# Row statistics placed behind the maxima of the next step in cross-attention, with POOL's deviation at the head of its step

**Profiler page.** How to read it: one execution, slowest core, us unless ns; L and a number is a source line. 1 busy time by engine, 2 the same in 40 slices (tenths; PEclk the granted TensorE clock), 3 DMA queues, 4 the chain that set the end, 5 groups by cost and what they waited for, 6 DMA issues and landing times.

```text
span 570.9 us, 30637 instructions
## 1 busy us (share of the span) xinstructions
PE 485.5 (85%) x11903; PEld 397.3 (70%) x11903; DVE 375.0 (66%) x1314; ACT 336.5 (59%) x985; POOL 309.4 (54%) x413
## 2 busy tenths in 40 slices
PE   2688999999999898898898899982899999999930
PEld 2466777777766666666666676761499999999930
DVE  5456888888867356676777777766156666666626
ACT  3466677777777577777888888763134343434410
POOL 2443545544546343676777777767255555555524
PEclk9989999999999899999999999985799999999985
DMA  9211111111110000111110101111322222222139
GB/s 236 76 49 43 53 56 55 46 50 51 55 57 24 11 17 19 32 33 30 37 33 28 42 30 37 37 32 52 83 57 72 66 68 69 70 61 71 53 130 322
DMA packets 40801, 34.93 MB, mean 61 GB/s; under 512 B 6413, under 2 KB 37263, under 8 KB 40736
## 3 DMA queue, kind: packets, MB, share of 16 engines
q1 hardware_dynamic: 24752, 19.62, 11.0%
q0 software_dynamic: 4320, 8.53, 4.5%
q10 hardware_dynamic: 11664, 5.88, 4.2%
HBM read 18.58 MB, written 11.68 MB: 53 GB/s over the span
## 4 chain that ended last, share of the span: by engine, by line
PE 68%; DVE 14%; issue 10%; DMA 3%; POOL 2%; ACT 1%; DVEq 1%; ACTq 1%; SPq 0%; POOLq 0%
PE p_scores L1025 11%; PE p_probsT L533 9%; PE p_scores L416 6%; PE p_att_bank L1034 6%; PE p_att_bank L523 6%; PE p_v_bank L1034 5%; PE p_scores L461 5%; PE p_att_bank L471 3%; PE p_scores L409 3%; PE p_qk L428 2%; PE p_v_bank L486 2%; PE p_att_bank L445 2%; PE p_v_bank L502 2%; DVE xn L711 2%; DVE x L314 1%
## 5 line engine op out<-in xcount | busy, mean ns | idle before, releaser
L662 POOL TENSOR_TENSOR k_heads<-qk,consts 128x512 f32<-128x512 f32 x64 | 66.6, 1041 | 88.6 <-DVE qk L724 59.3
L1110 POOL DMA_INDIRECT expert_results<-weighted,result_at x71 | 75.5, 1064 | 70.5 <-DVE weighted L1098 45.1
L560 ACT COPY probsT<-p_probsT 128x512 f32<-128x512 f32 x128 | 75.4, 589 | 24.6 <-PE p_probsT L533 23.9
L1074 ACT ACTIVATE hidden<-p_scores 128x512 f32<-128x512 f32 x71 | 42.4, 597 | 78.9 <-PE p_scores L1025 60.5
L737 DVE TENSOR_REDUCE shift<-p_scores 128x8 bf16<-128x512 f32 (+1 forms) x128 | 73.9, 618 | 22.5 <-PE p_scores L416 21.4
L533 PE MATMUL p_probsT<-consts,probs 128*128 128x128 f32 x512 | 80.0, 280 | 0.6 <-ACT probsT L560 0.2
L566 ACT ACTIVATE probs<-p_scores 128x512 f32<-128x512 f32 x128 | 77.6, 607 | 0.8 <-PE p_scores L461 0.7
L1025 PE MATMUL p_scores<-gotT,w_now 128*128 128x128 f32 x568 | 75.7, 277 | 0.8 <-ACT gotT L1077 0.8
L874 POOL DMA_INDIRECT sent_rows<-row,slot_u x64 | 64.2, 1003 | 15.8 <-issue 14.0
L1025 PEld LDWEIGHTS p_scores<-gotT,w_now 128*128 128x128 f32 x568 | 69.7, 193 | 1.1 <-ACT gotT L1077 1.1
L619 ACT COPY values<-p_v_bank 32x128 f32<-32x128 f32 x256 | 68.3, 267 | 2.3
(11 more groups left out here) (133 smaller groups left out, 965.7 us busy)
## 6 DMA issues: line engine op xcount, KB each, us to landing
got<-sent_rows ACTq DMA_DIRECT2D x71, 66.0 KB, 1.8
swapped<-raw SPq DMA_DIRECT2D x64, 64.0 KB, 1.9
w<-w_in SPq DMA_DIRECT2D x32, 128.0 KB, 2.3
back<-expert_results SPq DMA_DIRECT2D x8, 512.0 KB, 6.8
ctxT<-ctxT_in SPq DMA_DIRECT2D x32, 64.0 KB, 1.9
out<-x SPq DMA_DIRECT2D x8, 256.0 KB, 5.0
x<-x_in SPq DMA_DIRECT2D x4, 448.0 KB, 9.8
expert_results<-weighted,result_at POOLq DMA_INDIRECT x71, 2.4
```

What stands on the lines that cost most here:

```text
L560: nc.scalar.copy(probsT[:, 4 * half:4 * half + 4, :], p_probsT[:, :].rearrange("p (m q) -> p m q", q=P)).then_inc(s_pT, 1)
L662: nc.gpsimd.tensor_tensor(k_heads[:, :, BLK:], qk[:, 1:2, :].to_broadcast([P, G, P]), cv(C_HEAD, G).unsqueeze(2).to_broadcast([P, G, P]), ...
L1110: nc.gpsimd.indirect_dma_start(out=results, out_offset=bass.IndirectOffsetOnAxis(ap=result_at[:, slot:slot + 1], axis=0), in_=weighted[:, ...
```

**Old kernel.**

| what | value |
|---|---|
| median of 3 runs | 569.35 us |
| the profiled execution's own time | 572.79 us |
| its span in the profile | 570.9 us |
| mean granted TensorE clock | 0.957 |
| PE busy | 485.5 us (85%) |
| DVE busy | 375.0 us (66%) |
| ACT busy | 336.5 us (59%) |
| POOL busy | 309.4 us (54%) |
| chain that ended last | PE 68%, DVE 14%, issue 10%, DMA 3%, POOL 2% |

**Computes.**

```python
def _layernorm(x, axis=-1, eps=1e-05):
    m = jnp.mean(x, axis=axis, keepdims=True)
    v = jnp.var(x, axis=axis, keepdims=True)
    return (x - m) / jnp.sqrt(v + eps)
...
    x = x + _L0_attn_ref(_layernorm(x, axis=-1), L0_attn_w_qkv, L0_attn_w_out)
    x = x + _L0_xattn_ref(_layernorm(x, axis=-1), ctx_1024, L0_xattn_Wq, L0_xattn_bq, L0_xattn_Wk, L0_xattn_bk, L0_xattn_Wv, L0_xattn_bv, L0_xattn_Wo, L0_xattn_bo, 1)
    x = x + _L0_ffn_ref(_layernorm(x, axis=-1), L0_ffn_gate_w, L0_ffn_w1, L0_ffn_w2)
```

**Patch.** For cross-attention only, the row statistics leave the chunk behind the routing work and stand behind the maxima, ahead of the result addition. They are made for the tiles c+4 and c-2, which are normalised in the same step; before, they were made for c+5 and c-1, one step ahead of that. POOL's two instructions for the deviation (`var_eps`, `rstd`) move from the end of its step to the head, before the spreading of keys. The row sends of tile B-5 move from step B to step B+1. Self-attention keeps its order.

```diff
-        LAST_SENDS = {B - 1: [B - 6], B: [B - 5], B + 1: [B - 4, B - 3], B + 3: [B - 2, B - 1]}
+        LAST_SENDS = {B - 1: [B - 6], B + 1: [B - 5, B - 4, B - 3], B + 3: [B - 2, B - 1]}
...
+            stats_lead = 6 if own else 4
...
+            def deviation(h, c):
+
+                if runs(h, c, stats_lead) or (not own and runs(h, c, -2)):
+
+                    n = TURN * h + (c + stats_lead + base)
+                    both = 1 if own else 2
+                    nc.gpsimd.wait_ge(s_mv, n + 1)
+                    if exists(h, c, stats_lead - 1):
+                        wait(nc.gpsimd, s_xn, n)
+                    if not own and runs(h, c, -3):
+                        nc.gpsimd.wait_ge(s_xn3, TURN * h + (c - 2))
+                    nc.gpsimd.tensor_tensor(var_eps[:, 0:both], mean_var[:, 0:both, 1:2].squeeze(2),
+                                            eps[:, 0:1].to_broadcast([P, both]), ALU.add).then_inc(s_ve, 1)
+                    nc.gpsimd.wait_ge(s_ve, n + 1)
+                    nc.gpsimd.tensor_tensor(rstd[:, 0:both], var_eps[:, 0:both], minus_half[:, 0:1].to_broadcast([P, both]), ALU.pow).then_inc(s_rstd, 1)
...
             def pool_step(h, c):
...
+                if not own:
+                    deviation(h, c)
                 if own and runs(h, c, 2):
...
-                if runs(h, c, 5 + ahead) or (not own and runs(h, c, -1)):
...
+                if own:
+                    deviation(h, c)
...
+            def statistics(h, c):
...
+                if runs(h, c, stats_lead) or (not own and runs(h, c, -2)):
+
+                    n = count(stats_lead)
+                    if isinstance(h, int):
+                        wait(nc.vector, s_rstd, n)
+                    if runs(h, c, stats_lead):
...
+                        nc.vector.bn_stats(stats[:, 0, :], x_of(at(stats_lead))).then_inc(s_stats, 1)
+                    if not own and runs(h, c, -2):
+                        nc.vector.wait_ge(s_res, count(-2) + 1)
+                        plain(nc.vector)
+                        nc.vector.bn_stats(stats[:, 1, :], x_of(at(-2))).then_inc(s_st3, 1)
...
             def dve_step(h, c):
...
                 yield
+                if not own:
+                    statistics(h, c)
                 if own:
                     turn_qk(h, c)
                 add_result(h, c)
...
                 yield
-                if runs(h, c, 5 + ahead) or (not own and runs(h, c, -1)):
...
+                if own:
+                    statistics(h, c)
                 yield
                 if runs(h, c, 0):
```

More of the change, by code:

```diff
@@ L724, in turn_qk, with at, count @@
                 nc.vector.tensor_tensor(qk[:, :, :], turned_cos[:, :, :], turned_sin[:, :, :], ALU.add).then_inc(s_qk, 1)
+            def statistics(h, c):
+                def at(lead):
+                    return TURN * h + (c + lead)
+                def count(lead):
+                    return TURN * h + (c + lead + base)
+                if runs(h, c, stats_lead) or (not own and runs(h, c, -2)):
[3 more added lines that the diff above has]
+                    if runs(h, c, stats_lead):
+                        if own and isinstance(h, int) and c == -2:
+                            nc.vector.wait_ge(s_x[1], 64)
+                        if isinstance(h, int):
+                            plain(nc.vector)
+                        nc.vector.bn_stats(stats[:, 0, :], x_of(at(stats_lead))).then_inc(s_stats, 1)
+                    if not own and runs(h, c, -2):
+                        nc.vector.wait_ge(s_res, count(-2) + 1)
+                        plain(nc.vector)
+                        nc.vector.bn_stats(stats[:, 1, :], x_of(at(-2))).then_inc(s_st3, 1)
+                    if runs(h, c, stats_lead):
+                        nc.vector.wait_ge(s_stats, n + 1)
+                        plain(nc.vector)
+                        a = nc.vector.bn_aggr(mean_var[:, 0, :], stats[:, 0, :])
+                    if not own and runs(h, c, -2):
+                        nc.vector.wait_ge(s_st3, at(-2) + 1)
+                        plain(nc.vector)
+                        a = nc.vector.bn_aggr(mean_var[:, 1, :], stats[:, 1, :])
+                    a.then_inc(s_mv, 1)
             def dve_step(h, c):
```

**After the run.** Change in run time: +2.2%.

The changed kernel takes 582.77 us, the median of 10 runs (580.51 to 586.28), against 570.19 us of the kernel before in the same set (10 runs, 566.85 to 573.36). The ratio is 1.0225, 95% interval 1.0193 to 1.0257. The profiled execution spans 583.1 us.

What follows compares the result with a forecast made beforehand. The prediction took VectorE (DVE) to bound the middle cross-attention step, about 6.1 us. Its terms, 569.4 + 1 + 1.5 + 2.5 - 1.5, were given as about 572.5 us, range 566 to 579.

Steps and rivals of the forecast that it cites:

- Where the step's time stood: Middle of cross-attention: DVE bounds the step of about 6.1 us; moving the statistics brings att 0.74 us earlier.
- When xn starts: Middle cross step: xn some 2.1 us behind the maxima's end, where it was 1.31 us; 0.8 us added.
- How long xn takes: Middle cross step about 0.05 us longer; xn counted only as gaining from no longer meeting POOL's sends.
- a small gain, since xn no longer meets POOL's sends: Term of the sum for xn standing clear of POOL's row sends: -1.5 us.
- The sum: Whole kernel: 569.4 + 1 + 1.5 + 2.5 - 1.5, given as about 572.5 us.
- The latency: Middle cross steps: xn waits for the deviation made in its own step; about 0.05 us longer, some 20 steps, +1 us.
- Shared steps: Five steps of both attentions: cross statistics ahead of normalising, POOL's deviation behind the keys; 0.5 us each, +2.5 us.
- First cross steps: Some five steps: earlier att gives nothing, later xn holds TensorE; 0.3 us each, +1.5 us.
- The stated way to the other side: xn 0.34 us, quicker POOL: middle step loses 0.25 us over 20 steps, shared stall hidden; 565 us; over 0.5% faster 0.20.

**Why the prediction was wrong.**

The main cause of the outcome is a collision between two engines. In the changed kernel POOL starts spreading the keys over the heads (k_heads, 1.03 us) the moment the deviation is done, and that is also when VectorE (DVE) comes to xn, the normalising of rows that needs the deviation. The keys start first, in the median of the 21 middle cross steps 0.13 us ahead, and xn (0.34 us by itself) is held until they are over. The median of xn in cross-attention went from 343 to 989 ns, and the 21 middle steps from 126.6 us (mean of two traces) to 135.9: 9.3 us of the 11.1 by which the spans of the two pairs of traces differ, and of the 12.6 by which the medians do. With nothing changed but the keys waiting for xn, those steps took 128.0 and 128.5 us and the kernel was 4 to 6 us faster than the changed one (ratio to the kernel before 1.011 instead of 1.021). With the keys put beside xn in the kernel before, that one became 8.9 us slower (578.6 against 569.7).

The Trainium skill, "SBUF — State Buffer", section "Who interferes with whom", says that VectorE in a 2-port mode and GpSimd exclude each other: the one that issues first has the shared ports for the whole instruction. The traces agree as far as the hold goes: where keys and xn met, xn ended 0.08 to 0.09 us behind the keys in three kernels, with keys of 1.03, 1.04 and 0.60 us, while the full keys kept their 1.03 us. In which mode xn runs, no run here shows.

Point by point:

- *Where the step's time stood.* The prediction said that DVE bounds a middle step, and that moving the statistics frees att (the attention output handed to TensorE) by 0.74 us. The list of waits bears out the second: TensorE waited 5.1 us for att before, and in the changed kernel that wait is gone. It does not show the first: DVE itself stood idle for the projection for 28.8 us in 23 steps.
- *When xn starts.* Forecast 2.1 us behind the maxima; over the 21 middle steps the median was 2.02 us. That term held. In that stretch no xn of the changed kernel found DVE idle for the deviation by more than 0.13 us: the result addition ahead of it ended as late.
- *How long xn takes: the step that failed.* The prediction counted what xn gets away from ("a small gain, since xn no longer meets POOL's sends", 1.5 us) and did not ask what it gets beside. It summed a middle step to 0.05 us longer; measured were 0.44 us (9.3 us over 21 steps). The order on POOL was there to be read: the keys follow the deviation, and xn needs the deviation. The size was there too, in self-attention of the kernel before, where the same two instructions already met; there xn had a median of 1126 ns between 51 and 163 us:

```profile
179.22 1.04 POOL L662 TENSOR_TENSOR k_heads<-qk,consts 128x512 f32<-128x512 f32 x1 [0.96 <-DVE qk L724]
179.26 1.09 DVE L707 TENSOR_SCALAR xn<-x,mean_var,rstd 128x128 f32<-128x128 f32 x1
```

- *The sum.* Its terms as written add up to 572.9 us, not 572.5, which changes nothing in the outcome.
- *The latency.* Forecast at about 1 us in the middle. With the keys held back until xn is made, 1.3 to 2.0 us remain over the 21 steps, but two things are mixed in them. 11 of the 20 instances of xn between 245 and 365 us wait for the deviation, 3.8 us in all; 9 of these waits, 3.2 us, come in the step behind one in which the keys held another DVE instruction (`ratio`, 0.93 us instead of 0.16). How much of the remainder is latency and how much the collision that moved, no run separates. With the keys half as large, which holds `ratio` in no step and xn for 0.2 us, the middle was 0.8 us above the kernel before.
- *Shared steps* (those in which both attentions run). Forecast +2.5 us; the two traces of the changed kernel have 41.0 and 39.5 us there, those of before 40.0 and 38.0, so +1.3 us in the mean, hardly above their scatter. *First cross steps:* forecast +1.5 us; +0.4 us in the mean (31.0 and 31.7 against 31.9 and 29.9), not separable from scatter.
- *What stays open.* 9.3, 1.3 and 0.4 make 11.0 us, which is the difference between the traces; the further 1.5 us between the medians are not located. Nor do the runs settle why the kernel with the keys held back is still 1.1% above the kernel before: its middle has 1.7 us of 6.7, its shared steps 2.9 us (41.8 against 39.0), some 2 us are left over.

The stated way to the other side, a middle step 0.25 us shorter because xn stands clear of the sends, did not come: the middle with xn at 0.35 us was no shorter than before.

**What to carry to other kernels.**

When an instruction moves, ask what the other engine will be doing in its new place, and above all what that engine starts next when it has delivered what the moved instruction waits for. Here a short DVE instruction on the critical path that became ready just after a long POOL instruction had started paid for the whole of the long one. Ordering the long one behind it freed that one and put the hold on the next: check what comes beside the long one in each place that you give it. An instruction whose mean grows without a new shape is the sign to look for: compare minimum and median of a line, stage by stage, before looking at waits. A mean far above the minimum in the trace of before says that the kernel already pays for such a meeting somewhere.

**What the runs showed of the hardware.**

- The hold goes by POOL's whole instruction: shortening the keys by 0.43 us (1.03 to 0.60) shortened xn by 0.43 us (0.99 to 0.56) in the steps shown.
- The held instruction need not be large: beside keys of 1.04 us, a TENSOR_SCALAR of 128x2 took 0.93 us where it takes 0.16 us alone.
- Not every DVE instruction is held. With the keys running from 309.40 to 310.44, the result addition at 309.49, one operand of which lies in PSUM, took 0.29 us, as it does alone; xn behind it took 0.83.
- Row sends of POOL hold xn only now and then: in the kernel before, a row send begun first stretched xn from 0.34 to 0.59 us at 295.05, but not at 288.76.

```profile
288.60 1.06 POOL L874 DMA_INDIRECT sent_rows<-row,slot_u  x1 [0.17 <-issue]
288.76 0.34 DVE L707 TENSOR_SCALAR xn<-x,mean_var,rstd 128x128 f32 x1
...
294.56 1.06 POOL L874 DMA_INDIRECT sent_rows<-row,slot_u  x1 [0.17 <-issue]
...
295.05 0.59 DVE L707 TENSOR_SCALAR xn<-x,mean_var,rstd 128x128 f32 x1
```
